# Four cross-attention layers: first values by weight pieces, earlier context loads, float32 projections on 64 columns

**Profile.** The page is one execution under the profiler, slowest core; times in us unless marked ns, Lnnn a source line. Parts: engine busy times, 40 slices in busy tenths (PEclk is TensorE's granted clock), DMA queues, the critical chain, the costliest instruction groups (busy, mean ns, idle before and its releaser), DMA issues.

```text
span 423.0 us, 8112 instructions; the slowest of 8 cores (421.1 to 423.0 us)
## 1 busy us (share of the span) xinstructions
PE 406.9 (96%) x2923; PEld 356.1 (84%) x2923; DVE 256.1 (61%) x566; ACT 232.8 (55%) x564; POOL 83.8 (20%) x142
## 2 busy tenths in 40 slices
PE   6999999999998999999999999999999999899897
PEld 6779999998997888989999989997767987666796
DVE  2657675666678465766656745573694672887421
ACT  4565574555566455554645754463594552897310
POOL 0703351331433032422312322001002201000000
PEclk9999999999999999999999999999999999999999
DMA  7899996444344244343534223679513389800000
GB/s 181 222 279 283 242 348 225 155 181 151 124 151 174 74 139 137 132 143 132 155 138 150 101 100 132 192 263 322 215 48 91 132 258 270 289 2 2 2 0 23
DMA packets 15543, 67.26 MB, mean 159 GB/s; under 512 B 1752, under 2 KB 2840, under 8 KB 9232
## 3 DMA queue, kind: packets, MB, share of 16 engines
q1 hardware_dynamic: 11058, 58.77, 42.4%
q10 hardware_dynamic: 4446, 7.97, 6.6%
HBM read 66.50 MB, written 0.23 MB: 158 GB/s over the span
## 4 chain that ended last, share of the span: by engine, by line
PE 85%; ACT 5%; DVE 4%; DMA 3%; issue 1%; POOL 0%; ACTq 0%; DVEq 0%
PE bank_proj L251 11%; PE bank_proj L253 11%; PE bank_proj L252 11%; PE bank_proj L629 6%; PE bank_o L661 5%; PE bank_x L251 4%; PE bank_x L253 3%; PE bank_x L252 3%; PE bank_o L691 3%; PE bank_s L691 3%; PE bank_t L646 2%; DMA raw<-in_ctxT 2%; PE bank_o L802 2%; ACT ps L1101 2%; PE bank_s L782 2%; PE bank_t L782 2%
## 5 line engine op out<-in xcount | busy, mean ns | idle before, releaser
L1204 DVE TENSOR_TENSOR piece_low<-raw,piece_high 128x512 fp32r<-128x512 f32 x100 | 71.5, 738 | 10.2 <-ACT piece_high L940 10.2
L1597 POOL TENSOR_SCALAR p<-p,rinv 112x376 f32<-112x376 f32 x32 | 39.2, 1226 | 161.5 <-DVE rinv L1304 161.5
L940 ACT CAST piece_high<-raw 128x512 fp32r<-128x512 f32 x100 | 59.6, 621 | 3.8 <-DMA raw<-in_block 1.8
L251 PE MATMUL bank_proj<-ctxT_high,piece_high 128*128 128x376 f32 (+1 forms) x144 | 48.8, 339 | 2.3 <-DVE ctxT_low L1310 1.4
L252 PE MATMUL bank_proj<-ctxT_low,piece_high 128*128 128x376 f32 (+1 forms) x144 | 48.2, 335 | 0.0
L253 PE MATMUL bank_proj<-ctxT_high,piece_low 128*128 128x376 f32 (+1 forms) x144 | 48.2, 335 | 0.0
L251 PE MATMUL bank_proj<-vblock_high,ctxT_high 128*126 128x512 f32 (+1 forms) x120 | 46.6, 388 | 0.7 <-DVE vblock_low L1204 0.4
L253 PE MATMUL bank_proj<-vblock_high,ctxT_low 128*126 128x512 f32 (+1 forms) x120 | 45.9, 383 | 0.0
L252 PE MATMUL bank_proj<-vblock_low,ctxT_high 128*126 128x512 f32 (+1 forms) x120 | 45.8, 381 | 0.0
L978 ACT ACTIVATE kT_high<-bank_proj,cols 128x375 fp32r<-128x375 f32 x32 | 18.3, 572 | 40.4 <-PE bank_proj L253 40.4
L1204 DVE TENSOR_TENSOR vblock_low<-raw,vblock_high 128x512 fp32r<-128x512 f32 x38 | 31.2, 828 | 12.0 <-ACT vblock_high L940 12.0
(11 more groups left out here) (236 smaller groups left out, 864.4 us busy)
## 6 DMA issues: line engine op xcount, KB each, us to landing
raw<-in_block SPq DMA_DIRECT2D x32, 1024.0 KB, 6.3
qraw<-in_qw ACTq DMA_DIRECT2D x29, 256.0 KB, 3.7
raw<-in_m0up SPq DMA_DIRECT2D x4, 1024.0 KB, 5.0
raw<-in_m1up SPq DMA_DIRECT2D x4, 1024.0 KB, 7.8
raw<-in_block SPq DMA_DIRECT2D x8, 256.0 KB, 4.7
row<-in_rows SPq DMA_DIRECT2D x8, 224.0 KB, 10.7
raw<-in_l1q SPq DMA_DIRECT2D x1, 1024.0 KB, 9.2
raw<-in_l1kl SPq DMA_DIRECT2D x1, 1024.0 KB, 6.6
```

The lines of the kernel that those rows point to most:

```text
L251: pe.matmul(out, sh, mh, start=first, stop=False)
L940: nc.scalar.copy(split_piece(u)[0], raw_piece(u)).then_inc(w_high, 1)
L1204: nc.vector.tensor_tensor(low, raw_piece(u), high, ALU.subtract).then_inc(w_split, 1)
L1597: nc.gpsimd.tensor_scalar(p[:, n % 2, 0:SKB], p[:, n % 2, 0:SKB], rinv[:, n % 2:n % 2 + 1], None, ALU.mult).then_inc(p_normed, 1)
```

**Old kernel.**

| | before |
|---|---|
| median of 3 runs (lowest to highest) | 424.94 us (424.54 to 425.07) |
| the profiled execution: its time, its span | 424.9 us, 423.0 us |
| spans of the 8 cores | 421.1 to 423.0 us |
| granted TensorE clock | 0.999 to 1.0 (2.4 GHz) |
| TensorE busy | 406.9 us (96%) |
| VectorE, ScalarE, GpSimd busy | 256.1, 232.8, 83.8 us |
| share of the chain that ended last | PE 85%, ACT 5%, DVE 4%, DMA 3% |
| TensorE busy in 0 to 7 us, 7 to 12, 12 to 20 | 4.75, 3.40, 7.62 us |
| float32 products on featT in layer 0 (L629) | 256 records, 33.4 us busy |

**Computes.**

```python
# layer 0, twice with its own weights: 16 heads of 128
h  = layer_norm(x)
qh = (h @ wq + bq);  kh = (ctx @ wk + bk);  vh = (ctx @ wv + bv)
kh, vh = concat(kh, bias_k), concat(vh, bias_v)          # 376 keys
x  = x + softmax(qh @ kh.T / sqrt(128)) @ vh @ wo + bo
# then an MLP 512 -> 2048 -> 512
x  = x + gelu(layer_norm(x) @ w_fc1 + b_fc1) @ w_fc2 + b_fc2
# layer 1: 16 heads of 32, keys are ctx and x; rmsnorm, MLP 512 -> 2048 -> 512
# layer 2: 32 query heads of 16, 8 key heads; layer norm
# layer 3: one head of 512
x  = x + alpha * softmax(x @ wq.T @ (ctx @ wk.T).T / sqrt(512)) @ (ctx @ wv.T) @ wo.T
```

**Modification.**

`by_columns` replaces one float32 matmul on 128 stationary columns by two on 64 columns each, with outputs in partitions 0 to 63 and 64 to 127. It is used for Q, for the MLP's `up`, for the latent projections Q and KL and for the projections of layer 3 (`halves`). `first_values` makes the first quad's values chunk by chunk for all three key tiles: chunks 0 to 2 of every tile in the first unit, then the last chunk in each tile's own unit. Pieces 2 and 3 of the keys come after N in the order. SyncE issues all context chunks at once, and each later load of the start is issued one event sooner.

```diff
--- before.py
+++ after.py
@@ -122,7 +122,7 @@
     values = [f"V{g}" for g in range(NQUAD)] + ["l1v", "l2kv"]
 
     o = [("X",) + u for u in (pieces[0], pieces[1], ("V0", 0), ("V0", 1))]
-    after = {("K", 0): [("V0", 2), ("V0", 3)], ("V", 0, 2): pieces[2:QH],
+    after = {("K", 0): [("V0", 2), ("V0", 3)], ("N", 0): pieces[2:QH],
              ("Q", 0): [("V1", 0), ("V1", 1)], ("Q", 1): [("V1", 2), ("V1", 3)], ("R", 0): pieces[QH:LEAD + 2]}
     at = 0
     for w in work:
@@ -253,6 +253,14 @@
     return pe.matmul(out, sl, mh, start=False, stop=last)
 
 
+def by_columns(pe, out, stationary, moving, first, last):
+
+    for r in range(P // 64):
+        rows = slice(64 * r, 64 * (r + 1))
+        mm = pe.matmul(out[rows, :], stationary[:, rows], moving, start=first, stop=last)
+    return mm
+
+
 def program(nc, d, out):
     with ExitStack() as ctx:
         keep = lambda n, s, dt=F32: ctx.enter_context(nc.sbuf_tensor(n, s, dt))
@@ -499,29 +507,28 @@
 
                 load_context(0)
                 load_piece(0)
-                load_context(1)
-                load_context(2)
+                for k in range(1, C):
+                    load_context(k)
                 context_loaded(sp, 0)
-                load_context(3)
+                load_piece(1)
                 piece_loaded(0)
-                load_piece(1)
+                load_piece(2)
                 sp.dma_start(cols[:, :], d["cols"]).then_inc(cols_loaded, 16)
                 context_loaded(sp, 1)
-                load_piece(2)
+                load_piece(3)
                 context_loaded(sp, 2)
-                load_piece(3)
+                load_piece(4)
                 context_loaded(sp, 3)
-                load_piece(4)
+                load_piece(5)
                 piece_loaded(1)
-                load_piece(5)
+                sp.dma_start(x[:, :], d["x"]).then_inc(x_loaded, 16)
                 piece_loaded(2)
-                sp.dma_start(x[:, :], d["x"]).then_inc(x_loaded, 16)
+                load_query(0)
                 piece_loaded(3)
-                load_query(0)
+                load_query(1)
                 piece_loaded(4)
-                load_query(1)
+                load_piece(6)
                 piece_loaded(5)
-                load_piece(6)
                 load_piece(7)
                 sp.dma_start(vrow[:, :], d["vrows"][0:1, :]).then_inc(vrow_loaded, 16)
                 load_query(2)
@@ -565,8 +572,9 @@
                         ready(h)
                         for i in range(C):
                             for k in (2 * h, 2 * h + 1):
-                                mm = pe.matmul(to[i // 2][:, (i % 2) * SQ:(i % 2 + 1) * SQ], plain(name, k, i * P, P),
-                                               src(k), start=(k == 0 and i % 2 == 0), stop=(k == C - 1 and i % 2 == 1))
+                                mm = by_columns(pe, to[i // 2][:, (i % 2) * SQ:(i % 2 + 1) * SQ],
+                                                plain(name, k, i * P, P), src(k), k == 0 and i % 2 == 0,
+                                                k == C - 1 and i % 2 == 1)
                             if h and i % 2:
                                 mm.then_inc(done, 1)
 
@@ -589,8 +597,26 @@
                                       k == C - 1)
                     mm.then_inc(proj_done, 1)
 
+                def first_values(t):
+
+                    last = C - 1
+                    if t == 0:
+                        for k in range(last):
+                            split_ready(pe, "V0", k)
+                            for to in range(KT):
+                                if k == 0:
+                                    bank_turn(pe, ("V", 0, to))
+                                products(pe, unit_bank(("V", 0, to))[0:KW, :], key_tile(k, to), vpart("V0", k * D, D), k == 0,
+                                         False)
+                        split_ready(pe, "V0", last)
+                    products(pe, unit_bank(("V", 0, t))[0:KW, :], key_tile(last, t), vpart("V0", last * D, D), False,
+                             True).then_inc(proj_done, 1)
+
                 def V(quad, t):
-                    tile_values(("V", quad, t), f"V{quad}", t)
+                    if quad == 0:
+                        first_values(t)
+                    else:
+                        tile_values(("V", quad, t), f"V{quad}", t)
 
                 def L1V(t):
                     tile_values(("L1V", t), "l1v", t)
@@ -688,8 +714,8 @@
                         loaded(pe, f"m{m}up{i}")
                         for f in range(QH):
                             for k in range(C):
-                                mm = pe.matmul(up_banks[i % 2][:, f * SQ:(f + 1) * SQ], plain(f"m{m}up{i}", k, f * P, P),
-                                               feature(k), start=(k == 0), stop=(k == C - 1))
+                                mm = by_columns(pe, up_banks[i % 2][:, f * SQ:(f + 1) * SQ],
+                                                plain(f"m{m}up{i}", k, f * P, P), feature(k), k == 0, k == C - 1)
                             mm.then_inc(up_done, 1)
 
                     def down(i):
@@ -750,8 +776,7 @@
                         name = {"1Q": "l1q", "1KL": "l1kl", "2Q": "l2q"}[l + what]
                         loaded(pe, name)
                         for k in range(C):
-                            mm = pe.matmul(to[:, 0:SQ], plain(name, k, i * P, P), feature(k), start=(k == 0),
-                                           stop=(k == C - 1))
+                            mm = by_columns(pe, to[:, 0:SQ], plain(name, k, i * P, P), feature(k), k == 0, k == C - 1)
                     mm.then_inc(s["lat_done"], 1)
 
                 def scores(a, i, keys_of):
```

**Outcome.** Change in run time: -0.54%.

The kernel after takes 422.65 us (420.87 to 424.61, 9 runs) against 424.72 us (423.93 to 425.26, 9 runs). The ratio is 0.9946, with a 95% interval of 0.9927 to 0.9966: faster by 2.1 us, where 6.9 was forecast. The profiled execution took 422.65 us.

The account below looks back on a forecast made before the run. TensorE was taken to bound nearly the whole kernel (96% busy). Gains of 3.4 + 2.8 + 1.5 = 7.7 us took 424.9 to 417.2, set at 418.0 us for late VectorE and ScalarE waits; range 411 to 425.

Parts of the forecast that it names:

- The direction and the mechanism of the columns: Wherever TensorE runs without a break: two 64-column strips run at once, shortening a float32 product; faster by over 0.2% at 0.80.
- Two terms of that sum: In the 64-column products: 185 ns a product, 37 ns less than 222, and 0.16 us a block for changing shape.
- Going into and out of the 64-column shape: At each block of split products: entering and leaving the other shape costs 0.16 us.
- Up, latent and layer 3 products: Up blocks gain 3.4 us in all; latent and last-layer products gain 3.6 less about 0.8, that is 2.8 us.
- The rival with two strips held by the weight load: Split products stay at 222 ns, some 45 shape changes cost 0.16 us each: 430 us; slower had chance 0.15.
- Layer 0's query products: 128 query products in 32 blocks of four: each block gains 0.15 less 0.16 us, so nothing.
- The step that failed: Start of the kernel: early context chunks and three key tiles for each piece remove most TensorE idling, gaining 1.5 us.
- late waits of VectorE and ScalarE: Late in the kernel VectorE and ScalarE end some waits, so 418.0 us was taken instead of 417.2.
- three waits of one core: At the start TensorE idles 0.57 and 0.86 us for context splits and 0.38 us for a values piece.
- the third tile must wait for the second key unit's bank: At the start, this wait and five transfers sharing the same DMA limit the gain to 1.5 us.

**Why the prediction was wrong.**

**The direction and the mechanism of the columns were right.** The prediction said that two strips of 64 columns work at once, so a float32 product with 112 moving columns becomes shorter, in stretches where TensorE sets the pace. With that part alone the kernel took 420.35 us against 424.34, ratio 0.9912, and the time behind the start fell by 4.4 us. The records of the two strips start in pairs 7 ns apart.

**Two terms of that sum were mis-sized.** A product was forecast at 185 ns, 37 less than 222; it takes 192, 30 less. Going into and out of the 64-column shape was put at 0.16 us a block. A single up block, from the record ahead of it to the second record behind it, went from 4.02 us (273.33 to 277.35 on core 0) to 3.86 (274.75 to 278.61 on core 7), while its 16 products alone gain 0.48 (30 ns each): the difference, about 0.3 us, is the price of the change of shape. Two adjacent blocks gained 0.67 together, for they pay it once. Up, latent and layer 3 products were to give 6.2 us and gave 4.4. Nearly all of that is the product's size: 7 ns on 224 products are 1.6 us. The changes of shape cost 2.3 us in all, as the rest of the sum, where 2.1 was forecast, since each is dearer and there are fewer of them.

The Trainium skill, in TensorEngine Tiling (Array Packing), Key Properties, says that a change of tiling mode drains the engine. The traces fit that, and put the pair of changes at about 0.3 us. The Trainium skill, in TensorE: Matmul & The Clock Gate, LDWEIGHTS, puts a weight load at its columns divided by 1.2 in ns, by which 64 columns are an estimated 53 ns. The records start 48 ns apart on average, less than that, and the trace shows why: the loads of the two strips start 7 ns apart and run at the same time.

**The rival with two strips held by the weight load did not come.** It had a product stay at 222 ns and the kernel end at 430 us. A product took 192 ns, and the kernel was not slower.

**Layer 0's query products were counted by mistake.** The change does not touch them. They stay on 128 columns (256 records, 33.5 us busy, against 256 and 33.4 before). As their term was put at zero, the sum was not changed.

**The step that failed is the start: a gain of 1.5 us was forecast and it is a loss.** This is the main cause of the gap. Of the forecast sum of 7.7 us the start took away 2.7 (a loss of 1.2 on the middle core where 1.5 was to be gained), the shorter products 1.8, and the slowest core's distance to the middle one about 1.0, which leaves the 2.1 measured to within 0.1. (The forecast kept back 0.8 of the 7.7 for late waits of VectorE and ScalarE; no run singles out such a loss.) With the new start alone the kernel took 427.7 us against 424.3, ratio 1.0074. The new start issues the context chunks together and makes the first values weight piece by weight piece for three key tiles, each in a bank of its own. Its 1.5 us were read off three waits of one core (0.57, 0.86 and 0.38 us). That was the slowest: between 5 us and the transposes the cores of the kernel before idled 0.3 to 2.7 us, the middle one 0.7, so the middle core had less than 1.5 us to gain there. With the whole change it idled 1.5 us. The prediction saw that the third tile must wait for the second key unit's bank but did not follow who empties it. On ScalarE and VectorE the evictions of the key units stand between or behind the splits of the first values pieces, which wait for their loads: with the new start alone, on one core a load held ScalarE for 2.4 us, and the eviction came right behind. In the kernel before, whose values need those banks later, no core waited for them. By pieces, the second and third tile need them at once, and TensorE idled 0.3 to 2.4 us at a time for them. Splitting values pieces 2 and 3 behind the second key unit's eviction, with nothing else changed, took that idle time out of the timeline; the median time went from 422.7 to 421.0 us, in runs that overlap, and the median of all core executions from 418.5 to 417.6. Making the third tile whole in its own place again gave 421.0 and 417.2 us, the latter as with the 64-column products alone. So the bank waits are shown as the greater part of the loss. A smaller part, about 0.3 us, is that the shortened third tile no longer covers the way from the transposed x to the first query. The new order of loads, alone, changed nothing (424.5 against 424.3).

**The sum also had no term for a core that falls behind.** A middle core gained 3.1 us, the time 2.1. In the 9 runs of after, the 4 in which no core's mean clock fell under 0.998 took 420.9 to 421.7 us, the 5 others 422.7 to 424.6. One place of such a fall is core 1 in layer 2, windows of after (stretch in us, busy us and records of PE, PEld, DVE, ACT and POOL, then granted clock, DMA share, GB/s):

```profile
360.00:362.00 2.00, 1.35 (x13) 0.88 (x9) 1.84 (x7) 2.00 (x9) 0.00 (x0) 1.00 0.97 323
362.00:364.00 2.00, 1.81 (x15) 1.23 (x15) 1.06 (x4) 1.84 (x7) 0.00 (x0) 0.52 0.98 373
364.00:366.00 2.00, 2.00 (x22) 1.59 (x22) 1.71 (x7) 1.01 (x4) 0.00 (x0) 0.50 0.32 119
366.00:368.00 2.00, 2.00 (x26) 1.43 (x17) 1.02 (x5) 2.00 (x8) 0.00 (x0) 0.50 0.00 0
368.00:370.00 2.00, 1.85 (x19) 1.31 (x18) 1.35 (x5) 0.64 (x4) 0.00 (x0) 0.77 0.00 0
```

Behind a stretch in which TensorE was busy 1.35 of 2 us, the core runs at half clock for some 6.8 us, and its layer 2 takes 41.9 us instead of 39.4. What makes the falls more frequent was not settled. Of the core executions compared, a mean clock of 0.997 or less was seen in 4 of 248 before, in none of 80 with the new loads alone, in 6 of 32 with the new start alone, in 1 of 32 with the columns alone, and in 8 of 72 in after. Making layer 2's queries whole again left 7 of 72 and the same time. With the values pieces split behind the key evictions it was 3 of 56, and with the third tile made whole again 5 of 48, though its profile shows bank waits of 0.3 us at most. One trace shows a fall behind a long bank wait of the new start; the counts do not show that such waits cause most of them, and both falls in the profile of after lie in layer 2. That layer 2's shorter queries let TensorE idle more is only a guess.

**What to carry to other kernels.**

When work is moved ahead so that it takes more banks at once, follow each bank back to the instruction that empties it, and that engine's queue back to the load that holds it up; put the eviction ahead of what waits for data. A float32 product with 112 moving columns gains from 64-column strips in long blocks; a block of 16 products kept a third of its gain, and a block of four would by estimate lose (0.12 us against 0.3). Forecast the slowest of the cores and not the middle one, since single cores fall to half clock in some executions.

**What the runs showed of the hardware.**

- Float32 products of 128 rows by 64 columns with 112 moving columns start a record every 48 ns on average, in pairs 7 ns apart of which one starts every 96 ns; those on 128 columns start one every 111 ns.
- A change into 64-column work and back costs about 0.3 us.
- An idle time of TensorE of 2.44 us at the start of the kernel came with about 3.4 us at 1.2 GHz, and that core ended at 425.9 us where the middle one ended at 423.1. In layer 2 the same gaps did not bring a fall each time: with the whole change core 1 idled 0.49, 0.38 and 0.45 us between 358 and 363 us and fell to 1.2 GHz for 6.8 us, and core 0 idled 0.48, 0.37 and 0.45 us and kept 2.4 GHz.
- The middle cores of two parts nearly add up: 4.5 us gained by the columns, 1.5 lost by the start, 3.1 gained together. In the slowest core it was 4.0 gained, 3.4 lost and 2.1 gained together, with 4 runs of each part alone too few to say whether that differs from their sum.
